# The head of a spectral vision tower: fc1 in two steps of four PSUM banks a pair, and fc2 in halves into a bank of the gelus' sets

## The chip, the cores and the metric

The kernel runs on one core of a Trainium2 chip. The metric is the device time of one execution in microseconds (us); lower is better. All data are float32. The engines are TensorE (PE; the profile shows its weight loads apart as PEld), VectorE (DVE), ScalarE (ACT), GpSimd (POOL) and the DMA queues, of which SyncE (SP) issues most.

## The reference

Sixty-four images of 64x64 pixels go through a "token" stage of four spectral layers (a Fourier convolution with 20x20 modes kept, plus a 1x1 convolution, then a gelu, on 32 channels), and then through a head that turns the 32 channels of each pixel into one number. The change is in this head alone:

```python
x = coords @ fc0_w + fc0_b
x = jnp.transpose(x, (0, 3, 1, 2))
for sw, cw, cb in ((sw0, cw0, cb0), (sw1, cw1, cb1), (sw2, cw2, cb2), (sw3, cw3, cb3)):
    x1 = _spectral_conv(x, sw)
    x2 = jnp.einsum('bchw,oc->bohw', x, cw) + cb[None, :, None, None]
    x = _gelu(x1 + x2)
x = jnp.transpose(x, (0, 2, 3, 1))
x = _gelu(x @ fc1_w + fc1_b)          # fc1: 32 -> 64 channels, every pixel
return (x @ fc2_w + fc2_b)[..., 0]    # fc2: 64 -> 1
```

The result `h` (64 images of 64 rows of 64) then goes through a state-space block with a scan, a feed-forward block with eight experts and two layer norms. Those are called the tail here and do not change.

## The kernel before

The images are worked on in 32 pairs. The last spectral layer writes each pair, 128 partitions by 2048 columns (1 MB), to a scratch tensor in DRAM, `xt_dram`. The partitions are 4 groups `a` of 32 channels, so that a group of 32 rows times 512 columns is a block of pixels of one image pair.

The head reads the pairs back. Two buffers `xt_b[p]` alternate, `p` being the pair's parity; a `q` is a quad, that is two pairs. SP loads a buffer (`load_head`) as soon as TensorE has done the last fc1 matmul that reads it.

The PSUM has two sets of four banks, `ps_p` (`P_BANK`) and `ps_q` (`Q_BANK`). A pair needs eight "fills": for each half `dh` and each row group `a` two matmuls (`x` = 0, 1) of 32 rows by 64 output partitions by 512 columns, which together fill one bank. Matmuls on different row groups and output halves use different parts of the array. Before the change these eight fills are done in three steps of 3, 3 and 2 fills (`FILLS`), which alternate between the two sets. The fourth bank of each set is never used by fc1: it is the destination of fc2 (`FC2_BANK`), for even pairs in `ps_q`, for odd pairs in `ps_p`.

After each fc1 step ACT computes a gelu with bias over what the step filled (1536, 1536 and 1024 columns) into `g_fc[p]` (`px_buf` for even pairs and `g_b` for odd pairs in the profile). fc2 multiplies this by `fc2`: 32 matmuls of 128 rows by 32 output partitions by 128 columns a pair, in two halves of 16 that accumulate in one bank. When both are done, DVE adds the bias and writes 128 columns of `h_t`.

The order on TensorE is written out in `pe_head_round`: fc1 step 0, step 1, then the first half of fc2 of the pair before, fc1 step 2, the second half of fc2 of the pair before. Semaphores: `pe_f` counts fc1 steps, `f_act` counts gelus, `pe_h` counts finished fc2 results, `h_evac` counts the results that DVE has taken out of PSUM. `reached(eng, name, value)` is a wait that is left out when the value is zero or below. Engines take their instructions strictly in the order written. The tail begins on TensorE with matmuls on `h_t`, which wait for the last `h_evac`.

Every matmul of the head goes through the helper `mm` and so shows as L120 in the profile. Its tile names tell the two kinds apart: `32*64 32x512` is fc1 and `128*32 128x128` is fc2. A float32 matmul shows as two weight loads and two passes, so a step of 3 fills shows as 12 of each, a half of fc2 as 32. The gelus are L715, DVE's step is L723, the head's loads are L653, and the first matmuls of the tail are L775.

Of the kernel before, what the change touches and what calls it, by code (L numbers as in the profile page):

```python
# [8 lines left out]
ALU = mybir.AluOpType  # L9
ACT = mybir.ActivationFunctionType  # L10
# [3 lines left out]
PAIRS = IMAGES // 2  # L14
QUADS = IMAGES // 4
# [15 lines left out]
def build_kernel(nc, t, out):  # L31
    with ExitStack() as ctx:
        def sb(name, cols, rows=128):
            return ctx.enter_context(nc.sbuf_tensor(name, [rows, cols], F32))

        def ps(name, cols):
            return ctx.enter_context(nc.psum_tensor(name, [128, cols], F32))
# [59 lines left out]
        xt_b = (w_blk[:, 4096:6144], w_blk[:, 6144:8192])  # L97
# [5 lines left out]
        g_fc = (w_blk[:, 8192:12288], g_b[:, :])  # L103
# [15 lines left out]
        def mm(pe, *a, **k):  # L119
            return pe.matmul(*a, skip_group_check=True, **k)  # L120

        def first(i):
            return isinstance(i, int) and i == 0

        def reached(eng, name, value):

            if not (isinstance(value, int) and value <= 0):
                eng.wait_ge(s[name], value)

        def settle(pe):  # L130

            pe.sem_inc(s["pe_waited"], 1)
# [367 lines left out]
        def pe_step(l, q, n):  # L500
            return BACK_STEPS * l + 8 * q + n + 1
# [135 lines left out]

        HEAD_LOADS = 3 * (QUADS + 1)

        FILLS = ((0, 3), (3, 3), (6, 2))  # L640
        FC1_BANKS, FC2_BANK = (Q_BANK, P_BANK), (Q_BANK[3], P_BANK[3])

        def fc1_step(q, p, n):
            return 6 * q + 3 * p + n

        def load_head(sp, q, p):

            if first(q):
                sp.wait_ge(s["pe_e"], pe_step(LAST - 1, QUADS, 3))
            else:  # L650
                sp.wait_ge(s["pe_f"], fc1_step(q - 1, p, 2) + 1)
            sp.wait_ge(s[f"xt_store{p}"], 16 * (QUADS * LAST + q + 1))
            sp.dma_start(xt_b[p], xt_dram[:, 2 * q + p, :]).then_inc(s[f"xb_load{p}"], 16)  # L653

        def pe_fc1(pe, q, p, n):

            reached(pe, "f_act", fc1_step(q, p, n) - 1)
            if n == 0:
                pe.wait_ge(s[f"xb_load{p}"], 16 * (HEAD_LOADS + q + 1))
            settle(pe)  # L660
            at, fills = FILLS[n]
            for f in range(at, at + fills):
                dh, a = f // 4, f % 4
                for x in range(2):
                    c = 512 * (2 * dh + x)
                    last = mm(pe, FC1_BANKS[(3 * p + n) % 2][f - at][64 * x:64 * x + 64, :],
                              fc1[32 * a:32 * a + 32, :], xt_b[p][32 * a:32 * a + 32, c:c + 512],
                              start=True, stop=True)
            last.then_inc(s["pe_f"], 1)

        def pe_fc2(pe, q, p, dh):

            pe.wait_ge(s["f_act"], fc1_step(q, p, 2) + 1)
            if dh == 0:
                reached(pe, "h_evac", 2 * q + p - 1)
            settle(pe)
            for u in range(4 * dh, 4 * dh + 4):
                for g in range(4):
                    last = mm(pe, FC2_BANK[p][32 * g:32 * g + 32, 0:128], fc2[:, 32 * u:32 * u + 32],
                              g_fc[p][:, 512 * u + 128 * g:512 * u + 128 * g + 128], start=(u == 0), stop=(u == 7))  # L680
            if dh:
                last.then_inc(s["pe_h"], 1)

        def pe_head_round(pe, q):

            for p in range(2):
                pe_fc1(pe, q, p, 0)
                pe_fc1(pe, q, p, 1)
                behind = (q, 0) if p else (None if first(q) else (q - 1, 1))
                if behind:  # L690
                    pe_fc2(pe, *behind, 0)
                pe_fc1(pe, q, p, 2)
                if behind:
                    pe_fc2(pe, *behind, 1)

        def pe_head(pe):

            pe.wait_ge(s["s3_dve"], TURNS * 4)
            pe.wait_ge(s["s3_act"], TURNS * 4)
            pe.wait_ge(s["x_ready"], X0 + 128 * 4)  # L700
            pe_head_round(pe, 0)
            with pe.Fori(1, QUADS) as q:
                pe_head_round(pe, q)
            for dh in range(2):
                pe_fc2(pe, QUADS - 1, 1, dh)

        def act_fc1(act, q):

            for p in range(2):
                for n, (at, fills) in enumerate(FILLS):  # L710
                    act.wait_ge(s["pe_f"], fc1_step(q, p, n) + 1)
                    if n == 0:
                        reached(act, "pe_h", 2 * q + p - 1)
                    src = (ps_q, ps_p)[(3 * p + n) % 2]
                    nc.scalar.activation(g_fc[p][:, 512 * at:512 * (at + fills)], src[:, 0:512 * fills], ACT.Gelu,  # L715
                                         bias=fc1_b[:, 0:1]).then_inc(s["f_act"], 1)

        def dve_head_out(dve, q, p):

            dve.wait_ge(s["pe_h"], 2 * q + p + 1)  # L720
            at = 128 * (2 * q + p)
            dst = h_t[:, at:at + 128] if isinstance(at, int) else h_t[:, bass.ds(at, 128)]
            nc.vector.tensor_scalar(dst, FC2_BANK[p][:, 0:128], h_bias[:, 0:1], None, ALU.add).then_inc(s["h_evac"], 1)  # L723

        def view(buf, at, n=HALF):
            return buf[:, at:at + n]
# [12 lines left out]
        at = [0]  # L739
# [27 lines left out]

        def tail_pe(pe):
            pe.wait_ge(s["tail_in"], 16)
            pe.wait_ge(s["h_evac"], PAIRS)  # L770

            for c in range(4):
                for part in range(2):
                    for b in range(2):
                        last = pe.matmul(BANK[4 * part + c][64 * b:64 * b + 64, :], w_in[:, 64 * part:64 * part + 64],  # L775
                                         h_t[:, HALF * b + 512 * c:HALF * b + 512 * c + 512], start=True, stop=True)
# [37 lines left out]
            for c in range(4):  # L814
                pe.wait_ge(s["out_t_ready"], c + 1)
                for g in range(4):
                    o = 512 * c + 128 * g
                    last = pe.transpose(BANK[4 + c][:, 128 * g:128 * g + 128], out_t[:, o:o + 128], ident)
                last.then_inc(s["pe_rows"], 1)

            for h in range(2):
                pe.wait_ge(s["norm_done"], h + 1)
                for c in (2 * h, 2 * h + 1):
                    for g in range(4):
                        o = 512 * c + 128 * g
                        last = pe.transpose(BANK[4 + c][:, 128 * g:128 * g + 128], normed[:, o:o + 128], ident)
                    last.then_inc(s["pe_nt"], 1)
                for n in range(8 * h, 8 * h + 8):
                    c, b, half = n // 4, n // 2 % 2, n % 2
# [396 lines left out]
        def _(sp):  # L1226
# [84 lines left out]
        def _(dve):  # L1311
# [170 lines left out]
```

## Time and profile before

| | us |
|---|---|
| median of 3 runs | 1922.54 (1921.93 to 1923.91) |
| the profiled execution | 1916.59 |
| its span | 1914.8 |
| the head: first fc1 weight load to the tail's first | 1424.84 to 1587.70 (162.86) |
| busy in the span: PE / DVE / ACT / POOL | 1698.5 / 1082.3 / 1055.7 / 491.0 |

The span is the stretch in which the profiler saw engines at work. The profiled execution's own time is 1.8 us more, and it was 0.3% quicker than the median of the other runs. A difference worked out from the trace is to be added to the median.

### The profile page before, as it was taken

What the parts mean: (1) busy time and instruction counts of PE and PEld (TensorE: products, weight loads), DVE (VectorE), ACT (ScalarE), POOL (GpSimd) and SP (SyncE); (2) the same over time, 40 slices, a digit from 0 to 9 for tenths busy, and PEclk for the clock granted to TensorE, in tenths of its full rate; (3) what the DMA queues carried; (4) which work ended last, traced back from release to release, by engine and by line L of the source; (5) the groups of instructions that cost most, each with busy time, mean ns of one, the idle gap of its engine ahead of it and who ended that gap; (6) DMA issues with size and microseconds to landing.
All of it is one profiled execution on the core that took longest, in us unless ns stands there. A gap on an engine that the chain in (4) does not pass through costs nothing.

```text
span 1914.8 us, 152102 instructions
## 1 busy us (share of the span) xinstructions
PE 1698.5 (89%) x69122; PEld 1317.9 (69%) x69122; DVE 1082.3 (57%) x1709; ACT 1055.7 (55%) x1932; POOL 491.0 (26%) x661
## 2 busy tenths in 40 slices
PE   5799999997999989979998899799999995777695
PEld 5678878996788789968887899688865452333242
DVE  2556664554566645546665455466640006999658
ACT  1367774443677744436776354377777785333312
POOL 6133345001333430013335200133320001355100
PEclk8899998998999999999999999899999997999798
DMA  5545566665799966658999556399986560000000
GB/s 115 107 168 193 192 232 225 237 238 140 282 356 356 355 226 233 243 145 326 352 354 349 198 222 255 140 332 353 356 319 217 205 225 0 1 0 0 0 1 22
DMA packets 92570, 395.76 MB, mean 207 GB/s; under 512 B 29776, under 2 KB 46288, under 8 KB 46544
## 3 DMA queue, kind: packets, MB, share of 16 engines
q1 hardware_dynamic: 74064, 260.43, 39.7%
q10 hardware_dynamic: 18432, 134.23, 18.1%
q8 instruction: 61, 1.00, 0.2%
q14 instruction: 13, 0.11, 0.0%
HBM read 256.21 MB, written 138.41 MB: 206 GB/s over the span
## 4 chain that ended last, share of the span: by engine, by line
PE 77%; DVE 11%; issue 6%; DMA 2%; ACT 2%; POOL 0%; DVEq 0%; SPq 0%; POOLq 0%; ACTq 0%
PE ps_p L120 33%; PE ps_q L120 29%; PE ps_q L366 5%; DVE z_buf L959 4%; PE ps_q L529 3%; PE ps_p L529 3%; DMA xt_scratch<-px_buf 2%; DVE px_buf L956 2%; PE ps_p L871 1%; PE ps_p L833 1%; ACT px_buf L468 1%; PE ps_q L149 1%; DVE px_buf L1020 1%; DVE yt L377 0%; DVE px_buf L1010 0%
## 5 line engine op out<-in xcount | busy, mean ns | idle before, releaser
L344 POOL COPY t_in<-modes 128x200 f32 (+1 forms) x264 | 134.3, 541 | 988.5 <-PE ps_q L366 506.9
L399 DVE COPY z_buf<-ps_q 128x512 f32<-128x512 f32 x384 | 242.1, 684 | 222.1 <-PE ps_q L120 222.0
L377 DVE COPY yt<-ps_q 64x320 f32<-64x320 f32 x528 | 255.1, 483 | 96.0 <-PE ps_q L366 90.5
L120 PE MATMUL ps_q<-tabs,yt 64*40 64x64 f32 x16384 | 268.7, 222 | 27.2 <-issue 12.2
L468 ACT ACTIVATE px_buf<-ps_p 128x512 f32<-128x512 f32 x512 | 264.5, 603 | 38.2 <-PE ps_p L120 35.5
L120 PE MATMUL ps_p<-tabs,z_buf 40*64 40x64 f32 x16384 | 272.4, 221 | 9.8 <-issue 9.8
L377 ACT COPY yt<-ps_q 64x320 f32<-64x320 f32 x528 | 222.6, 422 | 103.8 <-PE ps_q L366 99.3
L120 PEld LDWEIGHTS ps_q<-tabs,yt 64*40 64x40 f32 x16384 | 252.4, 117 | 34.5 <-issue 34.5
L120 PEld LDWEIGHTS ps_p<-tabs,z_buf 40*64 40x64 f32 x16384 | 254.0, 135 | 19.1 <-issue 10.4
L366 PEld LDWEIGHTS ps_q<-tabs,t_in 64*128 64x128 f32 x2640 | 95.9, 140 | 123.0 <-issue 123.0
L120 PE MATMUL ps_p<-tabs,px_buf 64*64 64x40 f32 (+1 forms) x8448 | 138.3, 229 | 13.4 <-issue 13.4
L399 ACT COPY z_buf<-ps_q 128x512 f32<-128x512 f32 x128 | 74.9, 585 | 123.9 <-PE ps_q L120 123.9
L120 PEld LDWEIGHTS ps_p<-tabs,px_buf 64*64 64x64 f32 (+1 forms) x8448 | 132.7, 138 | 15.2 <-issue 15.2
L120 PE MATMUL ps_q<-tabs,h_w 64*64 64x40 f32 x7680 | 122.9, 227 | 3.8 <-issue 3.7
L366 PE MATMUL ps_q<-tabs,t_in 64*128 64x64 f32 x2640 | 113.9, 230 | 12.7 <-POOL t_in L348 12.7
L120 PEld LDWEIGHTS ps_q<-tabs,h_w 64*64 64x64 f32 x7680 | 117.0, 135 | 7.3 <-issue 4.0
L1175 POOL TENSOR_TENSOR px_buf<-px_buf 128x1024 f32<-128x1024 f32 x32 | 76.6, 2392 | 89.3 <-DVE z_buf L959 89.2
L120 PE MATMUL ps_q<-px_buf,fc 128*32 128x128 f32 (+1 forms) x1536 | 93.4, 391 | 3.2 <-ACT px_buf L468 2.2
L348 POOL TENSOR_SCALAR t_in<-t_in 128x200 f32<-128x200 f32 x132 | 94.3, 715 | 0.1
L1116 ACT ACTIVATE px_buf<-px_buf,w_raw 128x1008 f32<-128x1008 f32 x32 | 36.4, 1136 | 101.2 <-DVE px_buf L964 92.1
L585 DVE COPY h_w<-ps_p 128x480 f32<-128x480 f32 x96 | 55.1, 574 | 61.9 <-PE ps_p L120 61.9
L120 PE MATMUL ps_q<-tabs,px_buf 64*64 64x40 f32 x4608 | 79.8, 230 | 11.2 <-DVE marks L606 2.9
(213 smaller groups left out, 2431.9 us busy)
## 6 DMA issues: line engine op xcount, KB each, us to landing
px_buf<-xt_scratch SPq DMA_DIRECT2D x182, 1024.0 KB, 6.0
xt_scratch<-px_buf ACTq DMA_DIRECT2D x128, 1024.0 KB, 4.8
z_buf<-xt_scratch SPq DMA_DIRECT2D x48, 1024.0 KB, 5.8
w_raw<-in_sw SPq DMA_DIRECT2D x16, 400.0 KB, 10.2
px_buf<-in_x SPq DMA_DIRECT2D x4, 768.0 KB, 9.0
xr_scratch<-z_buf SPq DMA_DIRECT2D x2, 768.0 KB, 7.9
xr_scratch<-g_b SPq DMA_DIRECT2D x2, 768.0 KB, 8.9
z_buf<-xr_scratch SPq DMA_DIRECT2D x64, 24.0 KB
```

The costliest lines, as they stand in the source:

```text
L120: return pe.matmul(*a, skip_group_check=True, **k)
L344: nc.gpsimd.tensor_copy(turned[:, 0, :, :, r], src[:, :, :, r]).then_inc(s["t_in_ready"], 1)
L348: nc.gpsimd.tensor_scalar(turned[:, 1, :, :, 1], turned[:, 0, :, :, 0], -1.0, None, ALU.mult).then_inc(s["t_in_ready"], 1)
L366: last = pe.transpose(SLOT[v][r][:, 64 * k:64 * k + 64], t_in[rows, c:c + 128], ident[rows, rows])
L377: last = copy(dst[:, :, v].rearrange("p o (r x) -> p o r x", r=2), src[:, 16 * e:16 * e + 16, :, 0:KEPT // 2])
L399: return copy(z_px.rearrange("p (w o) -> p w o", o=CH)[:, :, c:c + 8], SLOT[half][e].rearrange("p (w o) -> p w o", o=8))
L468: nc.scalar.activation(xt_new[p][:, 512 * bank:512 * bank + 512], P_BANK[bank], ACT.Gelu).then_inc(s["x_ready"], 1)
L529: last = pe.transpose(dst, xt_b[p][rows, c:c + 128], ident[rows, rows])
L585: return copy(a_w[e].rearrange("p (m c) -> p m c", c=CH)[:, :, c0:c0 + cs], SLOT[n % 4][e][:, 0:40 * cs].rearrange("p (c m) -> p m c", m=40))
L956: V.tensor_tensor(scan_in[:, r], du[:, r], src[:, :], ALU.mult).then_inc(s["bu_done"], 1)
L959: V.tensor_tensor_scan(scan_h[:, r], decay[:, r], scan_in[:, r], 0.0, ALU.mult, ALU.add).then_inc(s["scan_done"], 1)
L1175: nc.gpsimd.tensor_tensor(y_t[:, r], y_t[:, r], hc[:, r], ALU.add).then_inc(s["y_added"], 1)
```

## The change

Each pair now has two fc1 steps of four fills, one for each half `dh`. Step `j` of a quad (0 to 3) is pair `j // 2`, half `j % 2`, and the running number of a step is `n = 4 q + j`. Even steps fill all four banks of `ps_p`, odd steps all four of `ps_q`. No bank is left for fc2. So fc2 works on one half at a time, `fc2(n)` for what step `n` made, two places behind: TensorE's order is fc1(n), fc2(n-2), fc1(n+1), fc2(n-1). It writes into bank 0 of the other set, the one of step n-1, of which the gelu has been split: first the 512 columns of bank 0 alone, then the other 1536. fc2(n-2) waits for that first small gelu. The halves no longer accumulate in PSUM. DVE writes the first half with the bias to `h_t` and adds the second half to it with a `tensor_tensor`. Before fc1(n) may fill bank 0 again, with the row group `a` = 0, it has to wait until DVE has taken fc2(n-3) out of it. The step therefore does `a` = 1, 2, 3 first, and waits on `h_evac` ahead of the last two matmuls.

```diff
-        FILLS = ((0, 3), (3, 3), (6, 2))
-        FC1_BANKS, FC2_BANK = (Q_BANK, P_BANK), (Q_BANK[3], P_BANK[3])
+        SETS = (P_BANK, Q_BANK)
...
-                sp.wait_ge(s["pe_f"], fc1_step(q - 1, p, 2) + 1)
+                sp.wait_ge(s["pe_f"], 4 * (q - 1) + 2 * p + 2)
...
+        def pe_fc1(pe, q, j):
+
+            n, p, dh = 4 * q + j, j // 2, j % 2
+            reached(pe, "f_act", 2 * n - 2)
+            if dh == 0:
                 pe.wait_ge(s[f"xb_load{p}"], 16 * (HEAD_LOADS + q + 1))
             settle(pe)
+            for a in (1, 2, 3, 0):
+                if a == 0:
+                    reached(pe, "h_evac", n - 2)
+                    settle(pe)
                 for x in range(2):
                     c = 512 * (2 * dh + x)
+                    last = mm(pe, SETS[dh][a][64 * x:64 * x + 64, :], fc1[32 * a:32 * a + 32, :],
+                              xt_b[p][32 * a:32 * a + 32, c:c + 512], start=True, stop=True)
             last.then_inc(s["pe_f"], 1)
...
+                pe.wait_ge(s["f_act"], 2 * n + 3)
             settle(pe)
             for u in range(4 * dh, 4 * dh + 4):
                 for g in range(4):
-                    last = mm(pe, FC2_BANK[p][32 * g:32 * g + 32, 0:128], fc2[:, 32 * u:32 * u + 32],
-                              g_fc[p][:, 512 * u + 128 * g:512 * u + 128 * g + 128], start=(u == 0), stop=(u == 7))
-            if dh:
-                last.then_inc(s["pe_h"], 1)
+                    last = mm(pe, SETS[1 - dh][0][32 * g:32 * g + 32, 0:128], fc2[:, 32 * u:32 * u + 32],
+                              g_fc[p][:, 512 * u + 128 * g:512 * u + 128 * g + 128],
+                              start=(u == 4 * dh), stop=(u == 4 * dh + 3))
+            last.then_inc(s["pe_h"], 1)
...
             with pe.Fori(1, QUADS) as q:
-                pe_head_round(pe, q)
+                for j in range(4):
+                    pe_fc1(pe, q, j)
+                    pe_fc2(pe, q if j >= 2 else q - 1, (j - 2) % 4)
+            for j in (2, 3):
+                pe_fc2(pe, QUADS - 1, j)
...
+            for j in range(4):
+                n, p, dh = 4 * q + j, j // 2, j % 2
+                act.wait_ge(s["pe_f"], n + 1)
+                reached(act, "pe_h", n - 3)
+                src = (ps_p, ps_q)[dh]
+                for at, end in ((0, 512), (512, 2048)):
+                    nc.scalar.activation(g_fc[p][:, 2048 * dh + at:2048 * dh + end], src[:, at:end], ACT.Gelu,
+                                         bias=fc1_b[:, 0:1]).then_inc(s["f_act"], 1)
...
+            for dh in range(2):
+                dve.wait_ge(s["pe_h"], 4 * q + 2 * p + dh + 1)
...
+                if dh == 0:
+                    nc.vector.tensor_scalar(dst, src, h_bias[:, 0:1], None, ALU.add).then_inc(s["h_evac"], 1)
+                else:
+                    dve.wait_ge(s["h_evac"], 4 * q + 2 * p + 1)
+                    nc.vector.tensor_tensor(dst, dst, src, ALU.add).then_inc(s["h_evac"], 1)
```

On TensorE, the loop over quads begins like this before the change (an even pair's fc1 into `ps_q` and `ps_p`, with the fc2 of the odd pair before, which reads `g_b`):

```order
L120 MATMUL ps_q<-px_buf,fc 64x512 [waits xb_load0]
L120 MATMUL ps_q<-px_buf,fc 64x512 x5
L120 MATMUL ps_p<-px_buf,fc 64x512 [waits f_act]
L120 MATMUL ps_p<-px_buf,fc 64x512 x5
L673 ISA
L128 REGISTER_ALU [waits f_act]
L120 MATMUL ps_p<-g_b,fc 32x128 [waits h_evac]
L120 MATMUL ps_p<-g_b,fc 32x128 x15
L128 REGISTER_ALU
L120 MATMUL ps_q<-px_buf,fc 64x512 [waits f_act]
L120 MATMUL ps_q<-px_buf,fc 64x512 x3
L120 MATMUL ps_p<-g_b,fc 32x128 [waits f_act]
```

And this is the same place now, with the fc2 of the two steps before:

```order
L656 ISA [waits f_act]
L120 MATMUL ps_p<-px_buf,fc 64x512 [waits xb_load0]
L120 MATMUL ps_p<-px_buf,fc 64x512 x5
L128 REGISTER_ALU
L120 MATMUL ps_p<-px_buf,fc 64x512 [waits h_evac]
L120 MATMUL ps_p<-px_buf,fc 64x512
L675 ISA
L120 MATMUL ps_q<-g_b,fc 32x128 [waits f_act]
L120 MATMUL ps_q<-g_b,fc 32x128 x15
L128 ISA
L120 MATMUL ps_q<-px_buf,fc 64x512 [waits f_act]
L120 MATMUL ps_q<-px_buf,fc 64x512 x5
```

The wait on `h_evac` has moved from the fc2 block into the middle of every fc1 step, between six matmuls and two, and the sets alternate from block to block.

On DVE the loop over quads was, before:

```order
L723 ISA [waits pe_h]
L723 TENSOR_SCALAR h_t<-ps_q,h_bias 128x128
L720 REGISTER_ALU
L723 ISA [waits pe_h]
L723 TENSOR_SCALAR h_t<-ps_p,h_bias 128x128
L1347 REGISTER_ALU
L1347 COMPARE_AND_BRANCH
```

and its first half is now:

```order
L719 ISA [waits pe_h]
L719 TENSOR_SCALAR h_t<-ps_q,h_bias 128x128
L714 REGISTER_ALU
L722 TENSOR_TENSOR h_t<-h_t,ps_p 128x128 [waits h_evac,pe_h]
L714 REGISTER_ALU
```

DVE now has an instruction for every step, two a pair, alternately from `ps_q` and `ps_p`.

## Rows read from the trace of the kernel before

**Rows 1.** The page: span, busy us (share of the span) and instructions of each engine

```profile
span 1914.8 us, 152102 instructions
PE 1698.5 (89%) x69122; PEld 1317.9 (69%) x69122; DVE 1082.3 (57%) x1709; ACT 1055.7 (55%) x1932; POOL 491.0 (26%) x661
```

**Rows 2.** Windows: start:end, length, busy us of each engine, granted clock, DMA share, GB/s

```profile
1440.86:1569.90 129.04, 128.82 (x2500) 64.88 (x2496) 9.11 (x26) 103.37 (x79) 0.00 (x0) 1.00 0.60 211
...
1424.84:1440.86 16.02, 14.67 (x225) 6.43 (x225) 0.35 (x1) 11.88 (x9) 0.00 (x0) 0.89 0.52 199
```

**Rows 3.** Timeline of one pair in the head: start, length, engine, [idle before <- releaser]

```profile
1448.48 1.53 ACT L715 ACTIVATE px_buf<-ps_p,fc_b 128x1536 f32<-128x1536 f32 x1
1448.70 0.23 PEld L120 LDWEIGHTS ps_q<-px_buf,fc 32*64 32x64 f32 x8 [0.24 <-issue]
...
1449.75 0.81 PEld L120 LDWEIGHTS ps_p<-g_b,fc 128*32 128x32 f32 x32 [0.81 <-issue]
...
1450.76 0.22 PEld L120 LDWEIGHTS ps_p<-px_buf,fc 32*64 32x64 f32 x12 [0.20 <-issue]
1450.76 0.67 PE L120 MATMUL ps_p<-px_buf,fc 32*64 32x512 f32 x6
1451.01 0.35 DVE L723 TENSOR_SCALAR h_t<-ps_p,h_bias 128x128 f32 x1 [4.63 <-PE ps_p L120]
...
1451.62 2.10 PE L120 MATMUL ps_q<-px_buf,fc 32*64 32x512 f32 x42
...
1451.95 1.54 ACT L715 ACTIVATE g_b<-ps_p,fc_b 128x1536 f32<-128x1536 f32 x1 [0.92 <-PE ps_p L120]
1452.63 0.81 PEld L120 LDWEIGHTS ps_q<-px_buf,fc 128*32 128x32 f32 x32 [0.81 <-issue]
1453.38 1.53 ACT L715 ACTIVATE g_b<-ps_q,fc_b 128x1536 f32<-128x1536 f32 x1
1453.64 0.21 PEld L120 LDWEIGHTS ps_p<-px_buf,fc 32*64 32x64 f32 x8 [0.20 <-issue]
...
1454.66 0.81 PEld L120 LDWEIGHTS ps_q<-px_buf,fc 128*32 128x32 f32 x32 [0.81 <-issue]
...
1454.81 1.11 ACT L715 ACTIVATE g_b<-ps_p,fc_b 128x1024 f32<-128x1024 f32 x1
1455.67 0.22 PEld L120 LDWEIGHTS ps_q<-px_buf,fc 32*64 32x64 f32 x12 [0.20 <-issue]
```

**Rows 4.** Timeline of the head's end and the first matmul of the tail

```profile
1583.85 1.11 ACT L715 ACTIVATE g_b<-ps_p,fc_b 128x1024 f32<-128x1024 f32 x1
...
1585.08 1.72 PEld L120 LDWEIGHTS ps_p<-g_b,fc 128*32 128x32 f32 x64 [0.56 <-issue]
...
1587.23 0.35 DVE L723 TENSOR_SCALAR h_t<-ps_p,h_bias 128x128 f32 x1 [1.92 <-PE ps_p L120]
...
1587.70 0.23 PEld L775 LDWEIGHTS ps_p<-h_t,w_raw 128*64 128x64 f32 x4 [0.91 <-issue]
```

**Rows 5.** Lines by form: DVE's only tensor_tensor of 128 columns out of PSUM (busy, mean ns)

```profile
L982 DVE TENSOR_TENSOR w_raw<-ps_q,w_raw 128x128 f32<-128x128 f32 x2 | 0.5, 287 | 17.0 <-PE ps_q L849 17.0
```

**Rows 6.** Timeline of the last layer's end and the head's start

```profile
1416.49 2.07 ACT L468 ACTIVATE px_buf<-ps_p 128x512 f32<-128x512 f32 x4 [0.19 <-PE ps_p L120]
...
1424.84 0.25 PEld L120 LDWEIGHTS ps_q<-px_buf,fc 32*64 32x64 f32 x12 [2.27 <-issue]
...
1426.11 1.54 ACT L715 ACTIVATE px_buf<-ps_q,fc_b 128x1536 f32<-128x1536 f32 x1 [1.45 <-PE ps_q L120]
...
1430.20 0.25 PEld L120 LDWEIGHTS ps_q<-px_buf,fc 32*64 32x64 f32 x12 [0.75 <-issue]
...
1431.95 1.48 PEld L120 LDWEIGHTS ps_q<-px_buf,fc 128*32 128x32 f32 x32 [1.50 <-issue]
...
1433.82 0.23 PEld L120 LDWEIGHTS ps_p<-px_buf,fc 32*64 32x64 f32 x8 [0.38 <-issue]
```

**Rows 7.** DMA issues from 1440 to 1560 us: count, KB each, median us to landing

```profile
px_buf<-xt_scratch SPq DMA_DIRECT2D x25, 1024.0 KB, 4.8
```

**Rows 8.** Timeline of SP's queue: start, length of the issue

```profile
1450.11 0.33 SPq L653 DMA_DIRECT2D px_buf<-xt_scratch  x1
```

More of the change, by code:

```diff
@@ L638, in build_kernel @@
         HEAD_LOADS = 3 * (QUADS + 1)
-        FILLS = ((0, 3), (3, 3), (6, 2))
-        FC1_BANKS, FC2_BANK = (Q_BANK, P_BANK), (Q_BANK[3], P_BANK[3])
-        def fc1_step(q, p, n):
-            return 6 * q + 3 * p + n
+        SETS = (P_BANK, Q_BANK)
         def load_head(sp, q, p):
@@ L650, in load_head, with pe_fc2 @@
             else:
-                sp.wait_ge(s["pe_f"], fc1_step(q - 1, p, 2) + 1)
+                sp.wait_ge(s["pe_f"], 4 * (q - 1) + 2 * p + 2)
             sp.wait_ge(s[f"xt_store{p}"], 16 * (QUADS * LAST + q + 1))
             sp.dma_start(xt_b[p], xt_dram[:, 2 * q + p, :]).then_inc(s[f"xb_load{p}"], 16)
-        def pe_fc1(pe, q, p, n):
-            reached(pe, "f_act", fc1_step(q, p, n) - 1)
-            if n == 0:
+        def pe_fc1(pe, q, j):
+            n, p, dh = 4 * q + j, j // 2, j % 2
+            reached(pe, "f_act", 2 * n - 2)
+            if dh == 0:
                 pe.wait_ge(s[f"xb_load{p}"], 16 * (HEAD_LOADS + q + 1))
             settle(pe)
-            at, fills = FILLS[n]
-            for f in range(at, at + fills):
-                dh, a = f // 4, f % 4
+            for a in (1, 2, 3, 0):
+                if a == 0:
+                    reached(pe, "h_evac", n - 2)
+                    settle(pe)
                 for x in range(2):
                     c = 512 * (2 * dh + x)
-                    last = mm(pe, FC1_BANKS[(3 * p + n) % 2][f - at][64 * x:64 * x + 64, :],
-                              fc1[32 * a:32 * a + 32, :], xt_b[p][32 * a:32 * a + 32, c:c + 512],
-                              start=True, stop=True)
+                    last = mm(pe, SETS[dh][a][64 * x:64 * x + 64, :], fc1[32 * a:32 * a + 32, :],
+                              xt_b[p][32 * a:32 * a + 32, c:c + 512], start=True, stop=True)
             last.then_inc(s["pe_f"], 1)
[L671 to L675, printed above, removed]
+        def pe_fc2(pe, q, j):
+            n, p, dh = 4 * q + j, j // 2, j % 2
+            if isinstance(n, int) and n == 2 * PAIRS - 1:
+                pe.wait_ge(s["f_act"], 2 * n + 2)
+                pe.wait_ge(s["h_evac"], n - 1)
+            else:
+                pe.wait_ge(s["f_act"], 2 * n + 3)
             settle(pe)
@@ L678, in pe_fc2 @@
                 for g in range(4):
-                    last = mm(pe, FC2_BANK[p][32 * g:32 * g + 32, 0:128], fc2[:, 32 * u:32 * u + 32],
-                              g_fc[p][:, 512 * u + 128 * g:512 * u + 128 * g + 128], start=(u == 0), stop=(u == 7))
-            if dh:
-                last.then_inc(s["pe_h"], 1)
[L684 to L694, printed above, removed]
+                    last = mm(pe, SETS[1 - dh][0][32 * g:32 * g + 32, 0:128], fc2[:, 32 * u:32 * u + 32],
+                              g_fc[p][:, 512 * u + 128 * g:512 * u + 128 * g + 128],
+                              start=(u == 4 * dh), stop=(u == 4 * dh + 3))
+            last.then_inc(s["pe_h"], 1)
         def pe_head(pe):
@@ L700, in pe_head @@
             pe.wait_ge(s["x_ready"], X0 + 128 * 4)
-            pe_head_round(pe, 0)
+            for j in range(4):
+                pe_fc1(pe, 0, j)
+                if j >= 2:
+                    pe_fc2(pe, 0, j - 2)
             with pe.Fori(1, QUADS) as q:
-                pe_head_round(pe, q)
-            for dh in range(2):
-                pe_fc2(pe, QUADS - 1, 1, dh)
-        def act_fc1(act, q):
[L709 to L715, printed above, removed]
+                for j in range(4):
+                    pe_fc1(pe, q, j)
+                    pe_fc2(pe, q if j >= 2 else q - 1, (j - 2) % 4)
@@ L716, in act_fc1 @@
+            for j in (2, 3):
+                pe_fc2(pe, QUADS - 1, j)
+        def act_fc1(act, q):
+            for j in range(4):
+                n, p, dh = 4 * q + j, j // 2, j % 2
+                act.wait_ge(s["pe_f"], n + 1)
[3 more added lines that the diff above has]
+                    nc.scalar.activation(g_fc[p][:, 2048 * dh + at:2048 * dh + end], src[:, at:end], ACT.Gelu,
                                          bias=fc1_b[:, 0:1]).then_inc(s["f_act"], 1)
@@ L718, in dve_head_out @@
         def dve_head_out(dve, q, p):
[L720 to L723, printed above, removed]
+            for dh in range(2):
+                dve.wait_ge(s["pe_h"], 4 * q + 2 * p + dh + 1)
+                at = 128 * (2 * q + p)
+                dst = h_t[:, at:at + 128] if isinstance(at, int) else h_t[:, bass.ds(at, 128)]
+                src = SETS[1 - dh][0][:, 0:128]
+                if dh == 0:
+                    nc.vector.tensor_scalar(dst, src, h_bias[:, 0:1], None, ALU.add).then_inc(s["h_evac"], 1)
+                else:
+                    dve.wait_ge(s["h_evac"], 4 * q + 2 * p + 1)
+                    nc.vector.tensor_tensor(dst, dst, src, ALU.add).then_inc(s["h_evac"], 1)
@@ L769, in tail_pe @@
             pe.wait_ge(s["tail_in"], 16)
-            pe.wait_ge(s["h_evac"], PAIRS)
+            pe.wait_ge(s["h_evac"], 2 * PAIRS)
             for c in range(4):
```

## Prediction

> **What bounds the kernel now.** I read the page first: PE is busy for 89% of the span and is the bound on average [rows 1]. The change touches only the head, so the windows come next. In the head's steady part, 129.04 us long, the record shows PE busy for 128.82 us at granted clock 1.00, and ACT for 103.37 us [rows 2]. The reader is to see that PE never pauses there, while ACT has a fifth of its time free and DVE is nearly idle.
>
> The timeline shows why. Take the pair that begins with the weight load at 1450.76 [rows 3]. From there to the next block's load at 1452.63 two fc1 steps take 1.87 us, a half of fc2 takes 1.01 (to 1453.64), the third fc1 step 1.02 (to 1454.66), the other half 1.01 (to 1455.67): 4.91 us. The pair before is some 0.08 longer: its third step starts at 1448.70 instead of right after the fc2, because it waits for a gelu. Over the steady window a quad takes about 9.9 us and a pair 4.95. A gelu of 1536 columns takes the place of the one before it every 1.43 us (1451.95 to 1453.38 to 1454.81), the one of 1024 takes 1.11, so ACT needs about 3.98 us of a pair and then waits 0.92 for PE [rows 3]. PE in the head is thus a string of blocks, each 0.9 to 1.0 us whether it holds 4 or 6 concurrent matmuls, and ACT stands 0.9 us behind.
>
> **The change part by part.**
>
> *Blocks removed.* A pair has five blocks now (three fc1, two fc2) and four afterwards. With every block at the 1.01 to 1.02 us of a switch between the two kinds [rows 3] that is 4.06 us a pair, against ACT's need. ACT's need changes little. A 512-column gelu has a pitch of about 0.5 (four in 2.07) [rows 6] and a 1536-column one 1.43, so a step costs ACT 1.95 and a pair 3.9. If nothing else waited, the pair would fall from 4.95 to about 4.1.
>
> *The wait that is added.* fc2(n-3) goes into bank 0 of the set that fc1(n) fills, and TensorE's order puts fc1(n) directly behind it. So the two matmuls of `a` = 0 wait for this chain: the fc2 must finish, DVE must see it, take it out, and tell PE. Its links have rows:
> - fc2's first weight load to the start of DVE's instruction: 1449.75 to 1451.01, 1.26 us [rows 3].
> - DVE's instruction: 0.35 for the tensor_scalar [rows 3]. The tensor_tensor that alternates with it has no row in the head. The only one of 128 columns out of PSUM took 0.287 [rows 5]; that is the bound below, the tensor_scalar's 0.35 the bound above. I take 0.287, so a mean of 0.32.
> - DVE's end to PE's weight load: 1587.23 + 0.35 = 1587.58 to 1587.70, 0.12 us [rows 4]. ACT to PE is the same: 1584.96 to 1585.08 [rows 4].
>
> The sum is 1.70 us from the start of fc2. PE reaches the waiting matmuls after 1.01 us of fc2, and issues the six of `a` = 1, 2, 3 meanwhile. They run for about 1.1 us, but that does not help. Queued behind the held pair is fc2(n-2), which uses all 128 rows and therefore needs the `a` = 0 rows too. The gelu of step n waits as well, since one increment of `pe_f` stands on the last matmul.
>
> *The held pair.* What do two matmuls of 512 columns cost when they run alone? No row shows two. The nearest is the block of four matmuls, 1.02 us to the next fc2 back to back and 1.05 when it started behind a wait (1448.70 to 1449.75) [rows 3]. The lower bound is the pure pitch of such a stream, from the first pass of one fc1 step to that of the next on the same rows, 1450.76 to 1451.62: 0.86 [rows 3]. That has no switch to fc2 in it, and a switch does follow here. I take 1.03, and keep 0.90 and 1.10 as ends.
>
> The Trainium skill ("TensorE: Matmul & The Clock Gate", Measured speedup vs the span model) says that concurrent tiles cost the duration of one matmul plus about 4 ns for each further tile. By that the pair alone would be 24 ns cheaper than all eight together, and the estimate for a step would be 1.5 us less over the head. The rows give nothing against it: 4 matmuls cost as much as 6. It speaks against this change, because six tiles issued early save next to nothing when two are left for later.
>
> *The loop that sets the pace* is then fc2 start, DVE, PE, held pair, next fc2 start: 1.26 + 0.32 + 0.12 + 1.03 = **2.73 us a step**, 5.46 a pair instead of 4.95. ACT is busy 1.95 of 2.73 and follows. fc2(n-2) needs the small gelu of step n-1, which ends some 0.8 us after the fc2 before it started, 1.9 before it is needed. fc1(n) needs the big gelu of step n-2, done some 4 us before.
>
> *The loads.* SP issues a load after the odd fc1 step, 1.4 us after that step's first weight load (1448.70 to 1450.11) [rows 3, 8]. It lands 4.8 us later in the median [rows 7]. Until the next use there are 3 x 2.73 - 1.4 = 6.8 us. No wait.
>
> *The start.* Counted from the first weight load: the first gelus start at 1.27 (1424.84 to 1426.11 [rows 6]), the big one ends at about 3.3, fc1(2) starts at 3.44 (0.12 behind it), fc2(0) at 4.47. From there each fc2 follows in 2.73. fc2(61), the last in the loop, starts at 4.47 + 61 x 2.73 = 171.0.
>
> *The end.* Behind fc2(61) the last two gelus run (start about 0.2 later, as 1454.81 is 0.15 behind the fc2 at 1454.66 [rows 3], and 0.5 + 1.53 long), then 0.12, fc2(63) 1.26, DVE 0.29, 0.12: 4.0. The tail's first weight load comes at 175.0.
>
> *The clock.* Before, the first 16 us had a granted clock of 0.89 [rows 2]. One fc1 step there took 1.75 (1430.20 to 1431.95) instead of 0.86 to 0.9 and the next fc2 1.87 (to 1433.82) instead of 1.05 [rows 6], a loss of about 1.7 us at the lower of the two levels, behind PE's pause of 2.27. That pause and more stand there afterwards too, so I add 1.7: 176.7 us. The head took 162.86 (1424.84 to 1587.70 [rows 4, 6]). The difference is **+13.9 us**.
>
> The trace's execution was 1916.59 us and the median 1922.54. Nothing outside the head changes, so 1922.54 + 13.9 = 1936.4.
>
> **The rivals.**
>
> *A. Forecast: the bank's hand-over through DVE is the pace.* 1936.4, with a range of its own. Low: step 1.26 + 0.32 + 0.12 + 0.90 = 2.60, 61 x 0.13 = 8 us less, 1928.5. High: 0.35 for DVE, 0.2 for the hand-over (a wait and a counter instruction stand in the middle of the step, which no row of before has) and 1.10: 2.91, 11 us more, 1947.4. Chance 0.83.
>
> *B. The other side: the block saved counts and the wait is covered.* This needs the chain of 1.70 us to be over when PE has done fc2 and issued six matmuls, or the hand-over to run beside the held pair. Then blocks of 1.02 set the pace until the loads do. A load would have 3 x 2.05 - 1.4 = 4.75 us, about the 4.8 that it takes [rows 7], so a step is about 2.1: 61 x 0.63 = 38 us under the forecast, 1898. The point that decides is a step of (162.86 - 4.47 - 4.0 - 1.7) / 61 = 2.50 us, that is a chain of 1.47 instead of 1.70 with the pair at 1.03. Against it: the 1.26 of fc2 to DVE is the same in every pair, and the order listing has the wait exactly there. Chance 0.08.
>
> *C. The links shrink to near 2.50*: if the held pair costs only the 0.8 of its stream and fc2's loads slip in under its drain, the time is within 0.2% of 1922.5. Measurements of this kernel tell about 0.2%, 3.8 us. Chance 0.04.
>
> *D. TensorE's clock falls.* Only two of eight parts of the array work while the held pair runs. The record of before shows the clock at the lower level only after pauses, and PE would have no recorded pause: the six matmuls end at about 2.1 after fc2's start, the pair starts at 1.70. If it stayed low, the fc2 block would cost 0.67 more (1.48 against 0.81 for its 32 loads [rows 3, 6]) and the pair 0.86 more, a step 4.26, and the head 93 us more: about 2030. Chance 0.05, mostly for parts of the head.
>
> **How the numbers follow.** The predicted time is A's. A's own 1928.5 to 1947 holds about 0.75. I widen it at the low end to 1926, where C begins, and at the high end to 1951, for short stretches of D or a further 0.07 in the hand-over. Beyond stand B, most of D and half of C. Slower by over 0.2%: A and D, 0.88. Within: C, 0.04. Faster: B, 0.08.
>
> **What the profile after would show.** In the timeline of the head: fc2 blocks every 2.7 us; 12 fc1 weight loads 1.0 behind each, then 4 more loads alone at about 1.7, released by DVE; DVE's instruction 1.26 behind fc2's first load, alternately 0.35 and 0.29 long; ACT idle about 0.8 before each small gelu, on PE; the chain that ended last running through DVE's `h_t` in every step. PE would still look busy throughout while its weight loads are sparser. The forecast is wrong if the four loads follow the twelve without a gap (B), or if the distance from them to the next fc2 is below 0.8 us (C), or if the granted clock in the head is under 1.00 beyond its first 16 us (D).

## The result and the profile after

The changed kernel takes 1932.91 us (median of 6, 1925.74 to 1937.57) against 1922.89 us for the kernel before (median of 6). The ratio is 1.0066, with a 95% interval of 1.0039 to 1.0093: slower by 10 us, where 13.9 were forecast. A later comparison gave 1.0044 (1.0024 to 1.0065).

The profiled execution has a span of 1923.9 us, 9.1 more than before. The head runs from 1424.05 to 1596.08 us, 172.03 us in place of 162.86 [rows 4, 6]. All of the difference lies in it, but for 0.8 us less ahead of it and 0.7 us more behind it.

The windows of the changed kernel, as in [rows 2]: first the head's first 16 us, then the rest of it.

```profile
1424.05:1440.05 16.00, 14.46 (x268) 7.19 (x272) 1.28 (x4) 13.02 (x13) 0.00 (x0) 1.00 0.64 232
1440.05:1596.08 156.03, 155.22 (x2816) 73.23 (x2804) 19.19 (x61) 123.70 (x117) 0.00 (x0) 1.00 0.52 188
```

PE is still recorded as busy nearly all the time and the granted clock is 1.00. But PEld, the weight loads, fell from a half of the time (64.88 of 129.04 in [rows 2]) to 0.47. The same number of loads is spread over more time. ACT's share stayed at about 0.8.

The timeline of the changed kernel over two steps, beside [rows 3]:

```profile
1439.34 0.81 PEld L120 LDWEIGHTS ps_q<-px_buf,fc 128*32 128x32 f32 x32 [0.81 <-issue]
...
1439.53 2.12 ACT L708 ACTIVATE g_b<-ps_p,fc_b 128x512 f32<-128x512 f32 x2 [0.47 <-PE ps_p L120]
1440.35 0.22 PEld L120 LDWEIGHTS ps_q<-px_buf,fc 32*64 32x64 f32 x12 [0.20 <-issue]
1440.62 0.35 DVE L719 TENSOR_SCALAR h_t<-ps_q,h_bias 128x128 f32 x1 [2.43 <-PE ps_q L120]
1441.09 0.22 PEld L120 LDWEIGHTS ps_q<-px_buf,fc 32*64 32x64 f32 x4 [0.52 <-issue]
1442.12 0.81 PEld L120 LDWEIGHTS ps_p<-px_buf,fc 128*32 128x32 f32 x32 [0.81 <-issue]
...
1442.23 2.12 ACT L708 ACTIVATE g_b<-ps_q,fc_b 128x512 f32<-128x512 f32 x2 [0.58 <-PE ps_q L120]
1443.13 0.22 PEld L120 LDWEIGHTS ps_p<-px_buf,fc 32*64 32x64 f32 x12 [0.20 <-issue]
1443.27 0.29 DVE L722 TENSOR_TENSOR h_t<-h_t,ps_p 128x128 f32 x1 [2.30 <-PE ps_p L120]
1443.67 0.22 PEld L120 LDWEIGHTS ps_p<-px_buf,fc 32*64 32x64 f32 x4 [0.32 <-issue]
1444.71 0.81 PEld L120 LDWEIGHTS ps_q<-g_b,fc 128*32 128x32 f32 x32 [0.81 <-issue]
```

Follow the step that starts at 1439.34. The 12 loads of the six early matmuls follow after 1.01 us. The 4 loads of the held pair come alone at 1441.09, 0.12 us after DVE has ended (1440.62 + 0.35). The next fc2 block comes 1.03 behind them. That is a step of 2.78 us. The next one, 1442.12 to 1444.71, is 2.59. Together 5.37 us a pair, against 4.95. ACT waits about 0.5 us for PE in each step, behind 2.12 us of gelus.

The page's "PE busy" does not show the loss, since six matmuls run while two wait. The merged group of weight loads does: it splits into x12 and x4 with a pause between, and the pause ends with DVE's instruction. The profile's chain of the work that ended last does not show the loss either: in this stretch it runs through TensorE's matmuls alone, in pieces of 2.58 to 2.77 us. The prediction had expected to see `h_t` in it.

### The profile page after: what moved, and what is told of

It reads as the page before. It is cut to its first block, busy times and chain, and to the rows that moved or that the text cites. A ratio compares the mean times of both kernels' runs of the same rounds, so it can differ in the third digit from the quotient of the medians.

```text
span 1923.9 us, 152290 instructions
## 1 busy us (share of the span) xinstructions
PE 1712.7 (89%) x69122; PEld 1320.9 (69%) x69122; DVE 1092.2 (57%) x1741; ACT 1064.5 (55%) x1964; POOL 491.8 (26%) x661
## 4 chain that ended last, share of the span: by engine, by line
PE 78%; DVE 11%; issue 6%; DMA 2%; ACT 1%; POOL 0%; DVEq 0%; SPq 0%; POOLq 0%; ACTq 0%
PE ps_p L120 33%; PE ps_q L120 30%; PE ps_q L366 5%; DVE z_buf L958 4%; PE ps_q L529 3%; PE ps_p L529 3%; DVE px_buf L955 2%; DMA xt_scratch<-px_buf 2%; PE ps_p L870 1%; PE ps_p L832 1%; ACT px_buf L468 1%; PE ps_q L149 1%; DVE px_buf L1019 0%; DVE px_buf L1009 0%; DVE yt L377 0%
## 5 line engine op out<-in xcount | busy, mean ns | idle before, releaser
L565 ACT COPY modes<-ps_q 128x400 f32 x48 | 30.1, 627 | 102.7 <-PE ps_q L120 102.7
```

## The experiments

All are edits of the changed kernel but one. Each was timed beside the kernel before, in two sessions: experiments 1, 2, 4 and 5 in the first (before: 1919.99 us), 3, 6, 7 and 8 in the second (before: 1918.00 us). The heads and steps are read from each one's own timeline. A step is from one fc2's first weight load to the next.

**1. Wait ahead of all eight matmuls.**

```diff
+            reached(pe, "h_evac", n - 2)
             settle(pe)
             for a in (1, 2, 3, 0):
-                if a == 0:
-                    reached(pe, "h_evac", n - 2)
-                    settle(pe)
```

> The changed kernel, but every fc1 step waits for DVE ahead of all eight matmuls and not between the six and the two. In the changed kernel's trace the steps are 2.78 and 2.59 us long by turns (from one fc2's first weight load to the next), 2.685 in the mean. Theory (the hand-over of the bank through DVE plus one fc1 block is the pace, and a block costs the same with two matmuls as with eight): nothing changes, mean step 2.68 to 2.72, head 172 to 174.5 us (172.0 in the changed kernel). Rival 1 (the six early matmuls do save time, because eight matmuls behind the wait cost more than two): mean step 2.80 or more, head 7 us or more longer. Rival 2 (TensorE now really pauses 0.7 us in each step, and its clock falls): granted clock in the head clearly under 1.00 and the head tens of us longer.

Ratio to before 1.0051 (1.0034 to 1.0068), head 175.51 us. Its timeline:

```profile
1500.36 0.81 PEld L120 LDWEIGHTS ps_q<-px_buf,fc 128*32 128x32 f32 x32 [0.81 <-issue]
...
1501.63 0.35 DVE L717 TENSOR_SCALAR h_t<-ps_q,h_bias 128x128 f32 x1 [2.58 <-PE ps_q L120]
1502.05 0.27 PEld L120 LDWEIGHTS ps_q<-px_buf,fc 32*64 32x64 f32 x16 [0.88 <-issue]
1503.13 0.81 PEld L120 LDWEIGHTS ps_p<-px_buf,fc 128*32 128x32 f32 x32 [0.81 <-issue]
...
1504.28 0.29 DVE L720 TENSOR_TENSOR h_t<-h_t,ps_p 128x128 f32 x1 [2.30 <-PE ps_p L120]
1504.68 0.27 PEld L120 LDWEIGHTS ps_p<-px_buf,fc 32*64 32x64 f32 x16 [0.74 <-issue]
1505.76 0.81 PEld L120 LDWEIGHTS ps_q<-g_b,fc 128*32 128x32 f32 x32 [0.81 <-issue]
1507.03 0.35 DVE L717 TENSOR_SCALAR h_t<-ps_q,h_bias 128x128 f32 x1 [2.47 <-PE ps_q L120]
1507.50 0.27 PEld L120 LDWEIGHTS ps_q<-px_buf,fc 32*64 32x64 f32 x16 [0.93 <-issue]
1508.58 0.81 PEld L120 LDWEIGHTS ps_p<-g_b,fc 128*32 128x32 f32 x32 [0.81 <-issue]
1509.73 0.29 DVE L720 TENSOR_TENSOR h_t<-h_t,ps_p 128x128 f32 x1 [2.34 <-PE ps_p L120]
1510.24 0.27 PEld L120 LDWEIGHTS ps_p<-px_buf,fc 32*64 32x64 f32 x16 [0.85 <-issue]
1511.32 0.81 PEld L120 LDWEIGHTS ps_q<-px_buf,fc 128*32 128x32 f32 x32 [0.81 <-issue]
```

The four steps shown are 2.77, 2.63, 2.82 and 2.74. These four repeat through the head, so the mean is 2.74 against 2.685, between the theory's 2.68 to 2.72 and the 2.80 of rival 1. With eight matmuls behind the wait the block to the next fc2 takes 1.08 us, with two 1.03. So issuing six of eight early is worth about 0.05 us a step and not three quarters of a block. Over 61 steps that is the 3.5 us by which the head is longer, 1 us over the range I gave. The steps differ among themselves because the time from DVE's end to PE's load is 0.07, 0.11, 0.12 and 0.22 in turn. Its mean of 0.13 is nearly the 0.12 of the changed kernel; why it varies was not tried. Rival 2 is out too. Here PE really does pause, and it shows:

```profile
1435.26:1594.77 159.51, 123.86 (x2816) 63.30 (x2809) 19.20 (x61) 123.77 (x117) 0.00 (x0) 1.00 0.51 184
```

PE is busy for 123.86 of 159.51 us, and the granted clock stays at the upper level.

**2. and 3. A later hand-over, by two amounts.**

```diff
                 src = SETS[1 - dh][0][:, 0:128]
+                reached(dve, "pad", 4 * q + 2 * p + dh)
+                nc.vector.memset(yt_buf[:, 1536:1792], 0.0).then_inc(s["pad"], 1)
```

> The changed kernel, with a useless memset of 256 columns on DVE between the end of each fc2 half and DVE's taking it out of PSUM. A memset of 32 columns took 0.09 us, so I estimate 0.2 to 0.35 us for this one. Theory (DVE's hand-over is on the path in every step): each step grows by just what DVE's start is later, the head by about 62 times that, 12 to 22 us. Rival (the pace is set by TensorE's blocks, 2 x 1.01 us a step, or by ACT's gelus, about 2.0 us a step, and DVE has slack): the head grows by under 3 us.

> The changed kernel with the same memset of 1024 columns on DVE ahead of each taking-out, where the run with 256 columns had steps of 2.80 us (mean) and DVE's end 1.65 us behind fc2's first weight load. Theory: a step is DVE's end plus 0.12 plus 1.03, so with the memset some 0.6 us longer a step is 3.4 us and the head 180.7 + 61 x 0.6 = 217 us, minus 1 if the clock does not fall at its start. Rival (only a part of the delay reaches the step, since TensorE has the six early matmuls and other cover): under 200 us.

The second has `yt_buf[:, 1024:2048]`. The first took 1.0073 (1.0056 to 1.009) of the time before with a head of 180.71 us, the second 1.0336 (1.0309 to 1.0362) with 232.25. One step of each, first 256 columns, then 1024:

```profile
1501.71 0.81 PEld L120 LDWEIGHTS ps_q<-px_buf,fc 128*32 128x32 f32 x32 [0.81 <-issue]
...
1502.95 0.27 DVE L719 MEMSET yt<- 128x256 f32 x1 [2.38 <-PE ps_q L120]
1503.14 0.23 DVE L721 TENSOR_SCALAR h_t<-ps_q,h_bias 128x128 f32 x1
1503.48 0.22 PEld L120 LDWEIGHTS ps_q<-px_buf,fc 32*64 32x64 f32 x4 [0.54 <-issue]
1504.52 0.81 PEld L120 LDWEIGHTS ps_p<-px_buf,fc 128*32 128x32 f32 x32 [0.81 <-issue]
```

```profile
1499.94 0.81 PEld L120 LDWEIGHTS ps_q<-g_b,fc 128*32 128x32 f32 x32 [0.81 <-issue]
...
1501.33 0.91 DVE L719 MEMSET yt<- 128x1024 f32 x1 [2.54 <-PE ps_q L120]
1502.16 0.23 DVE L721 TENSOR_SCALAR h_t<-ps_q,h_bias 128x128 f32 x1
1502.51 0.22 PEld L120 LDWEIGHTS ps_q<-px_buf,fc 32*64 32x64 f32 x4 [1.34 <-issue]
1503.54 0.81 PEld L120 LDWEIGHTS ps_p<-g_b,fc 128*32 128x32 f32 x32 [0.81 <-issue]
```

Both sizes of the delay were misjudged. In the first, 12 to 22 us were expected and 8.7 came, 0.9 of them ahead of the first fc2, where the granted clock was lower (0.91). The memset of 0.27 us moved DVE's end by only 0.03 behind the first half (1.63 to 1.66) and by 0.22 behind the second (1.44 to 1.66): it starts as early as the instruction alone did, the next one starts 0.19 behind it, before its recorded end, and is recorded as 0.23 long instead of 0.35. Why that is so was not tried. In the second, 217 us were expected and 232 came, since a step took 3.60 us instead of 3.4. What held is the rule that ties them, DVE's end behind fc2's first load, and the length of the step:

| | DVE's end, us | step, us | difference |
|---|---|---|---|
| changed, tensor_tensor | 1.44 | 2.59 | 1.15 |
| changed, tensor_scalar | 1.63 | 2.78 | 1.15 |
| memset of 256 columns | 1.66 | 2.81 | 1.15 |
| memset of 1024 columns | 2.45 | 3.60 | 1.15 |

The 1.15 is 0.12 from DVE to PE and 1.03 for the held pair.

**4. The first half taken out by a tensor_tensor too.**

```diff
-                    nc.vector.tensor_scalar(dst, src, h_bias[:, 0:1], None, ALU.add).then_inc(s["h_evac"], 1)
+                    nc.vector.tensor_tensor(dst, src, h_bias[:, 0:1].broadcast_to([128, 128]),
+                                            ALU.add).then_inc(s["h_evac"], 1)
```

> The changed kernel, with the first half taken out by a tensor_tensor with the bias broadcast over 128 columns, in place of the tensor_scalar with a pointer scalar. In the trace the steps behind a tensor_scalar are 2.78 us and those behind a tensor_tensor 2.59: 0.06 is the instruction's length (0.35 against 0.29), 0.12 its later start behind the fc2 (1.27 against 1.15 us). Theory 1 (the late start belongs to the tensor_scalar): both steps become 2.59, the head falls by 32 x 0.19 = 6 us to 166. Theory 2 (the late start belongs to the place in the loop, the wait on a register's value ahead of it): only 0.06 goes, the head falls by 2 us to 170. In both cases it stays slower than the kernel before (162.9).

Ratio 1.0051 (1.0029 to 1.0073), head 172.75 us. Its timeline:

```profile
1504.92 0.81 PEld L120 LDWEIGHTS ps_q<-g_b,fc 128*32 128x32 f32 x32 [0.81 <-issue]
...
1506.19 0.29 DVE L719 TENSOR_TENSOR h_t<-ps_q,h_bias 128x128 f32 x1 [2.42 <-PE ps_q L120]
1506.59 0.22 PEld L120 LDWEIGHTS ps_q<-px_buf,fc 32*64 32x64 f32 x4 [0.45 <-issue]
1507.62 0.81 PEld L120 LDWEIGHTS ps_p<-g_b,fc 128*32 128x32 f32 x32 [0.81 <-issue]
```

The tensor_tensor in the first place also starts 1.27 us behind the fc2. So theory 1 is out: the 0.12 do not go with the operation, and the step is 2.70. They go with DVE's loop, which begins with the second quad. The first quad is written out ahead of it, and there the changed kernel's own tensor_scalar starts at 1.15:

```profile
1434.10 0.81 PEld L120 LDWEIGHTS ps_q<-g_b,fc 128*32 128x32 f32 x32 [0.81 <-issue]
...
1435.25 0.35 DVE L719 TENSOR_SCALAR h_t<-ps_q,h_bias 128x128 f32<-128x128 f32 x1 [2.30 <-PE ps_q L120]
```

The head did not become shorter than in the first trace, because its start ran at a low clock in this execution (below). The fair partner is experiment 8, with the same granted clock of 0.72 in its first 16 us: 174.70 against 172.75 us, the 2 us that theory 2 gave.

**5. No hand-over.** This kernel leaves out taking fc2's results to `h_t` for all steps but the last two. All work on PE and ACT is kept; the waits on `h_evac` ahead of fc2's last block and of the tail, and DVE's own, are set to what is left.

```diff
             for a in (1, 2, 3, 0):
-                if a == 0:
-                    reached(pe, "h_evac", n - 2)
-                    settle(pe)
...
-            for p in range(2):
-                dve_head_out(dve, 0, p)
-            with dve.Fori(1, QUADS) as q:
-                for p in range(2):
-                    dve_head_out(dve, q, p)
+            nc.vector.memset(h_t[:, :], 0.0).then_inc(s["pad"], 1)
+            dve.wait_ge(s["pad"], 1)
+            dve_head_out(dve, QUADS - 1, 1)
```

> The changed kernel without the hand-over: DVE leaves out taking fc2's results out of PSUM for all steps but the last two, so fc1 need not wait for it (those columns of h_t are zero, set once by DVE at the head's start); all work on TensorE and ACT and all loads are kept. Theory: a step falls from 2.685 us to the two blocks on TensorE, 2.03 to 2.05, or to what the loads allow, about 2.1; head 134 to 141 us, 31 to 38 us less than the changed kernel and 22 to 29 less than the kernel before. Rival (something else is the pace: gelus, loads, or a clock that falls at this density): the head stays above 155 us.

Ratio 0.9868 (0.9838 to 0.9898), head 141.44 us, about 31 less than the changed kernel's 172.03. The top of the range was missed by 0.4, with the low clock of the head's start in it (0.70 in its first 16 us; experiment 8, with 0.72, is 33 us longer). Its timeline has steps of 2.05 (1501.79 to 1503.84), and every few steps one that waits for a load:

```profile
1501.79 0.81 PEld L120 LDWEIGHTS ps_q<-px_buf,fc 128*32 128x32 f32 x32 [0.81 <-issue]
...
1503.84 0.81 PEld L120 LDWEIGHTS ps_p<-px_buf,fc 128*32 128x32 f32 x32 [0.81 <-issue]
...
1505.38 1.12 PE L120 MATMUL ps_p<-px_buf,fc 32*64 32x512 f32 x16 [0.46 <-DMA px_buf<-xt_scratch]
```

The four blocks alone would thus have gained about what rival B put on them. Gelus, loads and clock are not what holds the changed kernel. Its other parts allow steps of 2.15 in the mean (131.02 us for 61). Between two waits for a load ACT too has no idle time left: its gelus start 2.00 to 2.07 us behind each other.

**6. The control: the kernel before with the long memset.**

```diff
+            reached(dve, "pad", 2 * q + p)
+            nc.vector.memset(yt_buf[:, 1024:2048], 0.0).then_inc(s["pad"], 1)
             nc.vector.tensor_scalar(dst, FC2_BANK[p][:, 0:128], h_bias[:, 0:1], None, ALU.add).then_inc(s["h_evac"], 1)
```

> The kernel before, with a memset of 1024 columns (an estimate of 0.9 us, from 256 columns in 0.27) on DVE ahead of each taking-out. Theory (before the change the hand-over was hidden, since fc2 had banks of its own): the pair stays at 4.95 us and the head at about 163 us, within 1 us. Rival (DVE's hand-over had a part in the pace before too): the head grows by 10 us or more.

The trace is clear. From one pair's first fc2 load to the next but one's, two pairs take 9.90 us (1500.17 to 1510.07), 4.95 each as before, though DVE is done 0.85 us later behind the second half of fc2 (2.46 us behind its first weight load instead of 1.61):

```profile
1500.17 0.81 PEld L120 LDWEIGHTS ps_p<-g_b,fc 128*32 128x32 f32 x32 [0.81 <-issue]
...
1503.66 0.91 DVE L724 MEMSET yt<- 128x1024 f32 x1 [3.93 <-PE ps_p L120]
...
1510.07 0.81 PEld L120 LDWEIGHTS ps_p<-g_b,fc 128*32 128x32 f32 x32 [0.81 <-issue]
```

The same memset costs the changed kernel about 60 us. The head was 165.14 us, 2.3 longer than in the first trace and not within the 1 us expected, with a granted clock of 0.68 in its first 16 us. The 2.3 lie at its two ends: 1.3 ahead of the first fc2, and 0.8 behind the last pair, where the tail waits for DVE and nothing hides the memset. From the first fc2 block to the last, 151.75 us became 151.89. The whole time came out at 1.0028 (1.0009 to 1.0046), some 5 us; only about half of that lies in the head, and where the rest lies was not traced.

**7. One hand-over a pair.** fc1 stays in two steps of four banks. Both halves of fc2 accumulate in bank 0 of `ps_p`, as one block behind the odd step, so only the even step waits for DVE, and only its gelu is split.

```diff
+                for p in range(2):
+                    pe_fc1(pe, q, 2 * p)
+                    pe_fc1(pe, q, 2 * p + 1)
+                    pe_fc2(pe, q if p else q - 1, 1 - p)
...
+                if a == 0 and dh == 0:
+                    reached(pe, "h_evac", i - 1)
+                    settle(pe)
...
+                    last = mm(pe, P_BANK[0][32 * g:32 * g + 32, 0:128], fc2[:, 32 * u:32 * u + 32],
...
+                              start=(u == 0), stop=(u == 7))
...
+                for src, at, end, to in ((ps_p, 0, 512, 0), (ps_p, 512, 2048, 0), (ps_q, 0, 2048, 2048)):
```

> One part of the change alone: fc1 in two steps of four banks a pair, but one hand-over through DVE a pair instead of two. Both halves of fc2 accumulate, as before the change, in bank 0 of the even steps' set, right behind the odd step and after the small gelu of the even one; only the even step waits for DVE, and only the even step's gelu is split. Theory: the pace is the cycle of that one bank. From the held matmuls' weight load: 1.27 to the small gelu, 0.69 for it, 0.12 to TensorE, fc2's first half 0.86, 1.27 from the second half's start to DVE, 0.35 in DVE, 0.12 back: 4.68 us a pair, against 4.95 before and 5.37 in the changed kernel. Head 152 to 156 us, 8 us (0.4%) less than before. Rival: the gain of four blocks over five needs the hand-over to be hidden altogether, and one hand-over a pair puts TensorE's pause on top of blocks that are no shorter: 4.95 or more, head 163 us or more.

Ratio 0.995 (0.9932 to 0.9967): it is faster than the kernel before, and than the changed one (median 1907.82 us against 1926.23 in experiment 8, in the same session). The head is 151.82 us, 11 less than before the change and 0.2 under the range expected. One pair of it:

```profile
1501.08 0.22 PEld L120 LDWEIGHTS ps_p<-px_buf,fc 32*64 32x64 f32 x4 [0.48 <-issue]
1501.75 0.41 PEld L120 LDWEIGHTS ps_q<-px_buf,fc 32*64 32x64 f32 x16 [0.45 <-issue]
1502.30 2.12 ACT L712 ACTIVATE px_buf<-ps_p,fc_b 128x512 f32<-128x512 f32 x2 [0.67 <-PE ps_p L120]
1503.10 1.72 PEld L120 LDWEIGHTS ps_p<-g_b,fc 128*32 128x32 f32 x64 [0.94 <-issue]
...
1505.25 0.35 DVE L720 TENSOR_SCALAR h_t<-ps_p,h_bias 128x128 f32 x1 [4.29 <-PE ps_p L120]
1505.72 0.22 PEld L120 LDWEIGHTS ps_p<-px_buf,fc 32*64 32x64 f32 x4 [0.49 <-issue]
```

The cycle of the one bank is as laid out: held pair to small gelu 1.22, to fc2 0.80, to DVE 2.15, DVE 0.35, back to PE 0.12, together 4.64. The next one is 4.56 (1505.72 to 1510.28 in the timeline), so the mean is 4.60. 4.68 had been expected.

**8. The changed kernel once more.**

> The changed kernel again, beside the others on one chip: head 172 to 174 us, 0.4 to 0.8% slower than the kernel before. Whether its first 16 us run at the full granted clock (1.00 in the first trace, 0.70 to 0.91 in three of the variants) differs from run to run and is worth up to 3 us.

Ratio 1.0044 (1.0024 to 1.0065), head 174.70 us. The steps are the same 2.77 and 2.59. The head's first 16 us:

```profile
1424.01:1440.01 16.00, 15.32 (x216) 6.93 (x220) 0.99 (x3) 10.95 (x11) 0.00 (x0) 0.72 0.52 199
```

The granted clock is 0.72 where the first trace had 1.00, and the head is 2.7 us longer, all of it up to the second fc2 block: the first starts 6.60 instead of 4.81 us behind the first weight load, and the step behind it is 3.51 instead of 2.66. The head is thus 0.7 over the range expected.

## Why the prediction was right

**The bound before.** PE's blocks, right. Experiment 6 shows that the hand-over played no part then. Experiment 5 shows what four blocks are worth if nothing is added.

**The added wait.** Right, link by link. DVE's instruction starts 1.27 and 1.15 us behind fc2's first weight load, ends 0.35 and 0.29 later, PE's loads follow 0.12 after it, and the next fc2 1.03 after those. The step goes one to one with DVE's end over a range of 1 us (experiments 2 and 3), and it falls to 2.05 without the hand-over (experiment 5).

**The size of a step.** Forecast 2.73, measured 2.685. The term that was off is "fc2's first weight load to the start of DVE's instruction", 1.26. It had been read from a loop with one instruction a pair, and taken for both. It holds for the first half's instruction (1.27); the second half's starts at 1.15. The prediction held it against rival B that the 1.26 "is the same in every pair". It is not: in the first two pairs of the kernel before, ahead of the loop, DVE starts 1.15 us behind fc2 (1434.86 to 1436.01, 1439.85 to 1441.00), so both values stood in that trace.

**The sum.** The head of 172.03 us is 4.7 under the 176.7 forecast. The 61 steps took 163.3 us instead of 166.5 (their mean is 2.677, since the first quad's are shorter), the start 4.81 instead of 4.47, the end 3.91 instead of 4.0, and the 1.7 for the clock did not come.

**The tensor_tensor.** The 0.287 of the nearest row was right (0.29).

**The held pair.** 1.03, as taken. Experiment 1 gives 1.08 for all eight in its place. The rule of the Trainium skill ("TensorE: Matmul & The Clock Gate", Measured speedup vs the span model) would make that difference 0.024 instead of the 0.05 measured, as an estimate; counted by recorded matmuls, two for each float32 tile, it would be 0.048. It is small in each, and the conclusion is the same.

**Gelus, loads.** Hidden, as said: ACT waits for PE in each step, and PE for no load. ACT's need was put at 1.95 us a step. The two gelus are recorded with 2.12, and in experiment 5, back to back, steps of them follow in 2.0 to 2.07, so ACT's wait is 0.5 and not the 0.8 forecast. That is off the path and cost nothing here.

**The clock.** The 1.7 us added for the head's start did not come in the profiled execution and came, with 2.7 us, in the second one. It was treated as a fixed term and is a variable one. Its reading was also a little high: an fc1 step with an fc2 behind it takes 1.01 us and an fc2 block 1.01 at the full clock [rows 3], which makes the loss 1.6. With 172.0 and 174.7 us in the two executions, the 176.7 forecast was 2 to 5 us high.

**Rivals.** B had the price of the blocks nearly right and the condition wrong. It put them at 24.5 us under the time before, and experiment 5, where its condition was made true, came out 23.9 under (1896.14 against 1919.99), 21.4 of it in the head. Its step of 2.1 was 2.15. C and D did not come.

## What to carry to other kernels

In this kernel a bank that goes from TensorE through a reader on DVE back to TensorE set the pace by the whole chain: the block that fills it (with DVE's start counted from that block's start), the reader's length, the signal back, and the matmuls that were held. Count the chain once for each hand-over, and compare it with the work that can lie between. Here two hand-overs a pair cost 0.4 us more than the block saved, and one a pair, with the other fc1 step behind it, made the same saving pay.

Issuing most of a group of concurrent matmuls ahead of a wait gained next to nothing here: the last two take 1.03 us to the next block and all eight 1.08, and what stands behind them in the queue waits.

A busy share can hide a stall. Where an engine runs several operations side by side, look for the pieces into which a group of loads has split.

Read a link of a chain from the loop and from the iterations ahead of it, for each place that will use it: here the two gave 1.26 and 1.15 us.

## What the runs showed of the hardware

In the loop, the start of DVE's instruction behind fc2's first weight load differs by 0.12 us with its place (1.27 and 1.15), whatever the operation (experiment 4). In the quad written out ahead of the loop it is 1.15 to 1.16 in both places, in the kernel before, in the changed one and in experiment 4. In the order listings of the loop, a separate instruction that carries the wait stands ahead of the slower one. That this is the cause was not tried by itself.

The granted clock of the head's first 16 us was 1.00, 1.00, 0.91, 0.89, 0.89, 0.72, 0.72, 0.70, 0.70 and 0.68 in ten traces. The changed kernel had 1.00 once and 0.72 once. All ten have a pause of TensorE of 2.1 to 2.6 us just ahead of the head's first matmul. The length of that pause does not sort them (2.52 us with 1.00, 2.51 with 0.72), so what decides stays open. Later pauses of 0.5 to 0.7 us in every step (experiment 1) left the clock at 1.00.
